# First scatter stage of a graph kernel: comparison keys spread by a TensorE product into PSUM, masks in PSUM, one pair of sum banks, table fill in one-row pieces

## The edit

The spread load of `keyall` goes out of the scatter stage. In its place a small DMA brings the two digits of the group's keys to two partitions, and a TensorE product with the constant matrix `places` (128 in its first row, 1 in its second) writes the 512 keys to all partitions of PSUM bank 6. VectorE's comparison reads them there. The mask `later` is copied once to PSUM bank 7, and the count of repeats reads it there. To free these banks the group sums use banks 4 and 5 for every group, where before two pairs took turns. The fill of `node1` writes the same rows with another assignment of rows to partitions, so that every contiguous piece is one row of 768 bytes, where it was eight rows (6 KB).

The diff, cut to its core; left out are names, counts of constants, and the last small fill, which is changed in the same way:

```diff
@@ -104,6 +104,8 @@
         digits = sb("digits", [P, CH])
+        places = sb("places", [P, P], F16)
+        digit_rows = sb("digit_rows", [P, 2, GS], F16)
...
@@ -199,7 +202,8 @@
         b_index, b_src = sem("b_end_index_ready"), [sem(f"b_src_rows_gathered{b}") for b in range(2)]
-        b_dst, b_hilo, b_keyall = ([sem(f"b_{n}_loaded{b}") for b in range(2)] for n in ("dst_rows", "digits", "keys"))
+        b_dst, b_hilo, b_rows = ([sem(f"b_{n}_loaded{b}") for b in range(2)] for n in ("dst_rows", "digits", "digit_rows"))
+        b_keys, s_masks = sem("b_keys_spread"), sem("later_mask_copied")
         b_stats, b_moments, b_negmean = sem("b_stats"), sem("b_moments"), sem("b_means_negated")
@@ -352,9 +356,9 @@
-                        sp.wait_ge(b_same, g - 1)
-                    sp.dma_start(keyall[:, b, :], keyrow[bass.ds(g, 1), :].to_broadcast([P, GS])).then_inc(b_keyall[b], 16)
-                    sp.dma_start(node1[bass.ds(g * FILL, FILL), :].rearrange("(p r) f -> p r f", p=P), blank[:])\
+                        sp.wait_ge(b_keys, g - 1)
+                    sp.dma_start(digit_rows[0:2, b, :], hilorow[bass.ds(g, 1)].rearrange("g d m -> (g d) m")).then_inc(b_rows[b], 16)
+                    sp.dma_start(node1[bass.ds(g * FILL, FILL), :].rearrange("(r p) f -> p r f", p=P), blank[:])\
                         .then_inc(s_filled, 16)
...
@@ -465,7 +469,9 @@
             pool.memset(ones[:], 1.0).then_inc(s_pool_const, 1)
-            pool.wait_ge(s_pool_const, 8)
+            pool.iota(placei[:], pattern=[[0, P]], base=P, channel_multiplier=1 - P).then_inc(s_pool_const, 1)
+            pool.memset(digit_rows[:], 0.0).then_inc(s_pool_const, 1)
+            pool.wait_ge(s_pool_const, 10)
             pool.affine_select(out=ident[:], in_=ident[:], compare_op=ALU.not_equal, fill=1.0, base=0,
@@ -473,6 +479,7 @@
             pool.tensor_copy(digits[:], digiti[:]).then_inc(s_pool_const, 1)
+            pool.tensor_copy(places[:], placei[:]).then_inc(s_pool_const, 1)
@@ -681,7 +688,7 @@
                         last = act.activation(summed[:, b, 2 * c:2 * c + 2, 0:F],
-                                              bank[4 + 2 * b + c][:].rearrange("p (s f) -> p s f", s=2)[:, :, 0:F],
+                                              bank[4 + c][:].rearrange("p (s f) -> p s f", s=2)[:, :, 0:F],
                                               ACT.Copy)
...
@@ -921,12 +928,12 @@
                 def repeated(g, b, uses):
-                    dve.wait_ge(b_keyall[b], 16 * uses)
+                    dve.wait_ge(b_keys, g + 1)
                     if before(g, 2):
                         dve.wait_ge(b_mm, g - 1)
                     for s in range(4):
-                        last = dve.tensor_scalar(same[:, b, s, s * P:GS], keyall[:, b, s * P:GS],
+                        last = dve.tensor_scalar(same[:, b, s, s * P:GS], bank[6][:, s * P:GS],
                                                  keys[:, 1, s, bass.ds(g, 1)], None, ALU.is_equal)
@@ -934,7 +941,7 @@
                     for s in range(4):
-                        last = dve.tensor_tensor_reduce(masked[:, s, s * P:GS], same[:, b, s, s * P:GS], later[:, 0:GS - s * P],
+                        last = dve.tensor_tensor_reduce(masked[:, s, s * P:GS], same[:, b, s, s * P:GS], bank[7][:, 0:GS - s * P],
                                                         1.0, 0.0, ALU.mult, ALU.add, repeats[:, b, s:s + 1])
@@ -986,8 +993,11 @@
                                       table[:, c, 0, 4:CH, :], ALU.subtract).then_inc(s_table, 1)
+                dve.wait_ge(s_table, 2)
+                dve.tensor_copy(bank[7][:], later[:]).then_inc(s_masks, 1)
                 upper_digits(1, 1, 1)
                 lower_digits(0, 0)
+                dve.wait_ge(s_masks, 1)
                 repeated(0, 0, 1)
...
@@ -1180,6 +1190,13 @@
+                def spread_keys(g, b, uses):
+                    pe.wait_ge(b_rows[b], 16 * uses)
+                    if before(g, 1):
+
+                        pe.wait_ge(b_same, g)
+                    pe.matmul(bank[6][:], places[:], digit_rows[:, b, :], start=True, stop=True).then_inc(b_keys, 1)
+
                 def transposes(g, b):
@@ -1201,11 +1218,12 @@
                     pe.wait_ge(b_msg, g + 1)
-                    if before(g, 2):
-                        pe.wait_ge(b_copied, g - 1)
+                    if before(g, 1):
+
+                        pe.wait_ge(b_copied, g)
                     for i in range(4):
                         for j in range(i + 1):
-                            o = bank[4 + 2 * b + i // 2][:, (i % 2) * 256:(i % 2) * 256 + F]
+                            o = bank[4 + i // 2][:, (i % 2) * 256:(i % 2) * 256 + F]
                             last = pe.matmul(o, same[:, b, j, i * P:(i + 1) * P], group_msg[:, b, j, 0:F],
@@ -1214,6 +1232,7 @@
                         transposes(g + 1, 1 - b)
+                        spread_keys(g + 1, 1 - b, uses + b)
                         degrees(g + 1)
@@ -1232,6 +1251,7 @@
                 pe.wait_ge(s_table, 2)
+                spread_keys(0, 0, 1)
                 look_up(0, 0)
@@ -1313,6 +1333,7 @@
             pe.wait_ge(b_copied, G)
+            pe.wait_ge(b_repeats, G)
             for m in range(HB):
```

More of the change, by code:

```diff
@@ L129, in gnn_kernel @@
             digiti = own("digiti", [P, CH], I32)
+            placei = own("placei", [P, P], I32)
             ids_int = own("ids_int", [G, 2, EG], I32)
@@ L366, in layer1 @@
                 sweep(sp, G // 2, lambda j: [loads(j * 2 + b, b, j + 1) for b in range(2)])
-                sp.dma_start(node1[G * FILL:NR, :].rearrange("(p r) f -> p r f", p=P), blank[:, 0:GS // P, :])\
+                sp.dma_start(node1[G * FILL:NR, :].rearrange("(r p) f -> p r f", p=P), blank[:, 0:GS // P, :])\
                     .then_inc(s_filled, 16)
@@ L821, in _ @@
             dve.wait_ge(s_vprep, 7)
-            dve.wait_ge(s_pool_const, 12)
+            dve.wait_ge(s_pool_const, 15)
             def stats_of(st, s_stats, n, source):
@@ L1115, in _ @@
         def _(pe):
-            pe.wait_ge(s_pool_const, 12)
+            pe.wait_ge(s_pool_const, 15)
             pe.wait_ge(s_idsf, 1)
```

## The computation

```python
h = relu(layernorm(x))
# first layer (a graph convolution, two rounds of the same form)
fwd = segment_sum(h[src], dst, n) / max(deg_in, 1)
bwd = segment_sum(h[dst], src, n) / max(deg_out, 1)
h = relu(concat([h, fwd, bwd]) @ W1 + b1)          # "layer1" in the kernel
...                                                # "layer2": the same with W2, b2 and no relu
x = x + h
# then: layernorm, relu, segment_sum(edge_attr, dst), a three-layer MLP, x = x + result
```

## Baseline

| what | before |
|---|---|
| time, median of 3 runs | 4495.09 us (4494.81 to 4498.89) |
| profiled execution: own time, span | 4494.09 us, 4492.1 us |
| busy share of the span: PE, PEld, DVE, ACT, POOL | 84%, 72%, 69%, 49%, 74% |
| DMA, mean over the span | 171 GB/s |
| scatter stage, stretch 1060 to 1160 us: PE, DVE, ACT, POOL | 78%, 71%, 35%, 84% |
| same stretch: DMA engines' busy share, granted TensorE clock | 67%, 0.91 of full speed |

### Profiler output for the unedited kernel

The page is one execution under the profiler, slowest core; times in us unless marked ns, Lnnn a source line. Parts: engine busy times, 40 slices in busy tenths (PEclk is TensorE's granted clock), DMA queues, the critical chain, the costliest instruction groups (busy, mean ns, idle before and its releaser), DMA issues.

```text
span 4492.1 us, 96303 instructions
## 1 busy us (share of the span) xinstructions
PE 3762.5 (84%) x24326; PEld 3234.2 (72%) x24326; DVE 3118.5 (69%) x10906; ACT 2194.1 (49%) x5395; POOL 3306.0 (74%) x3155
## 2 busy tenths in 40 slices
PE   8999877777777757666767677679999999999999
PEld 5666566666666656666666666668888888888888
DVE  8999876776777752322222222279999999999998
ACT  6777633333333322222222222257777777777776
POOL 6666488888888877888888888756666666666665
PEclk9999999999989988888888888889999999999999
DMA  7889766666666657888888888866666666666664
GB/s 231 257 250 259 214 163 163 163 163 163 163 161 162 162 128 190 204 204 198 204 204 194 204 204 198 194 124 135 136 132 135 135 133 135 133 134 136 133 135 101
DMA packets 898744, 767.65 MB, mean 171 GB/s; under 512 B 193759, under 2 KB 735203, under 8 KB 898707
## 3 DMA queue, kind: packets, MB, share of 16 engines
q1 hardware_dynamic: 657234, 600.12, 43.5%
q0 software_dynamic: 241472, 167.10, 27.8%
HBM read 457.42 MB, written 309.52 MB: 171 GB/s over the span
## 4 chain that ended last, share of the span: by engine, by line
PE 38%; DMA 9%; POOL 6%; issue 5%; DVE 2%; SPq 1%; ACT 1%; DVEq 0%; ACTq 0%; POOLq 0%
PE bank L1360 8%; DMA keyall<-keyrow 5%; PE bank L1375 4%; PE bank L1373 4%; PE bank L1374 4%; DMA ends<-pre,index 4%; POOL node L561 3%; POOL ends L546 3%; PE bank L1333 2%; PE bank L1337 2%; PE bank L1334 2%; PE bank L1338 2%; PE bank L1335 2%; PE bank L1347 2%; PE bank L1349 2%
## 5 line engine op out<-in xcount | busy, mean ns | idle before, releaser
L525 POOL DMA_INDIRECT pre<-summed,rep_index x392 | 641.2, 1636 | 154.1 <-issue 115.9
L561 POOL DMA_INDIRECT node<-summed,rep_index x392 | 623.9, 1592 | 132.4 <-issue 112.8
L592 POOL TENSOR_TENSOR resid<-node_out,b3s 128x128 f32<-128x128 f32 x784 | 336.8, 460 | 486.4 <-DVE rows L1109 482.4
L760 ACT ACTIVATE small<-bank,bias_small 128x512 f32<-128x512 f32 x784 | 533.9, 681 | 109.6 <-PE bank L1338 62.4
L1021 DVE TENSOR_SCALAR same<-keyall,keys 128x512 f32<-128x512 f32 (+3 forms) x392 | 138.0, 413 | 645.8 <-DMA keyall<-keyrow 645.8
L1169 PE MATMUL bank<-upper,table 112*128 112x256 bf16 x2744 | 403.6, 318 | 202.2 <-DVE upper L912 196.1
L1062 DVE SCALAR_TENSOR_TENSOR z<-bank,bias,small 128x512 f32<-128x512 f32 x784 | 548.9, 740 | 13.2 <-ACT small L760 8.1
L1169 PEld LDWEIGHTS bank<-upper,table 112*128 112x128 bf16 x2744 | 303.2, 113 | 291.1 <-DVE upper L912 214.2
L602 POOL TENSOR_TENSOR z_lo<-z,z_hi 128x512 fp32r<-128x512 f32 x392 | 494.8, 1280 | 13.9 <-ACT z_hi L792 13.9
L715 ACT ACTIVATE endsT<-bank,b1col 128x512 f32<-128x512 f32 x98 | 67.3, 687 | 839.3 <-PE bank L1250 839.3
L546 POOL DMA_INDIRECT ends<-pre,index x392 | 381.7, 974 | 124.2 <-issue 112.1
(11 more groups left out here) (137 smaller groups left out, 9778.3 us busy)
## 6 DMA issues: line engine op xcount, KB each, us to landing
node<-blank SPq DMA_DIRECT2D x98, 768.0 KB
node_out<-node SPq DMA_DIRECT2D x196, 384.0 KB, 3.5
rows<-in_x_dram SPq DMA_DIRECT2D x196, 256.0 KB
pre<-node_out SPq DMA_DIRECT2D x196, 256.0 KB, 3.2
keyall<-keyrow SPq DMA_DIRECT2D x196, 256.0 KB, 5.2
rows<-pre SPq DMA_DIRECT2D x196, 256.0 KB, 4.5
normed<-in_x_dram SPq DMA_DIRECT2D x196, 256.0 KB, 5.3
y<-node_out SPq DMA_DIRECT2D x196, 256.0 KB
```

The lines of the kernel that those rows point to most:

```text
L525: pool.indirect_dma_start(pre1, bass.IndirectOffsetOnAxis(ap=rep_index[:, b, s:s + 1], axis=0), summed[:, b, s, 0:F], None, compute_op=ALU ...
L561: pool.indirect_dma_start(node1, bass.IndirectOffsetOnAxis(ap=rep_index[:, b, s:s + 1], axis=0), summed[:, b, s, :], None, compute_op=ALU. ...
L760: act.activation(small[:, m, :], bank[first_bank + m][:], ACT.Identity, scale=SLOPE, bias=bias_small[:, m:m + 1]).then_inc(ready, 1)
```

## Timing with the edit

The edit saved 2.3% of the run time.

| what | time, us | against the kernel before, 95% interval |
|---|---|---|
| before, median of 4 runs of the same comparison | 4496.37 | |
| with the change, median of 4 runs (4389.29 to 4393.88) | 4391.78 | ratio 0.9767, 0.9756 to 0.9779 |

The kernel got faster by 104.6 us. The profiled execution took 4389.29 us, its span is 4387.3 us. Nearly all of the difference lies in the scatter stage. GpSimd's first scatter starts at 561.75 us before and at 560.48 us after; its last one ends at 1663.45 us before and at 1558.59 us after, which is 104.9 us earlier, and the spans differ by 104.8 us. Over the whole stage the busy time of the 196 gathers fell from 275.1 to 196.1 us and that of the 392 scatters from 641.2 to 620.4 us, together by 99.8 us. Per group that is 1101.7 / 98 = 11.24 us before and 998.1 / 98 = 10.18 us after.

The account below looks back on a forecast made before the run. GpSimd was taken to bound the first layer's scatter stage. A group falling from about 11.2 to 10.1 us, plus 0.1 us for landing waits, saves 0.95 to 1.0 us over 98 groups, about 95 us: 4400 us, 4383 to 4438 in 8 of 10 cases.

Parts of the forecast that it names:

- GpSimd bounds the stage: First layer's scatter stage: scatters, gathers and 0.3 us issue gaps fill 200 us; a group takes about 11.2 us.
- The comparison shuts GpSimd out: Scatter stage: a gather starting with VectorE's SBUF-to-SBUF key comparison takes 2.06 us; input in PSUM should end the blocking.
- other VectorE work: Scatter stage: what ran beside the next gather, which took 1.00 us; the prediction did not name it further.
- The forecast sum: Scatter stage, per group: 4 x 1.57 + 2 x 1.01 + 6 x 0.3 gives 10.1 us.
- scatters that wait for the landing of those before: Scatter stage: allowance of 0.1 us for scatters waiting for the previous group's landing.
- The group before: Scatter stage, old kernel: four scatters and two gathers take about 11.2 us.
- VectorE's round: Scatter stage: VectorE's work per group, said to lengthen by 0.5 us or so and stay below 10 us.
- The fill in 1024 pieces instead of 128: Fill's DMA: time follows bytes, and dropping 256 KB of spread keys pays for the additional packets.
- The way to a slower kernel: Scatter stage's DMA: at fixed 117 ns a packet, engines bound it at 13 us a group, about 4680 us; slower 0.04.

## Looking back

### Why the prediction was right

**The main cause.** In the first layer's scatter stage GpSimd is almost never without work, and VectorE held it up: two of VectorE's instructions, while they read all of their large inputs from SBUF, lengthened the gathers and scatters beside them. With both of VectorE's reads put back from PSUM to SBUF, the key comparison and the count of repeats, the changed kernel took 4497.5 us, as the kernel before (4495.5 us), while it kept every other part of the change (the finer fill, the TensorE product, the single pair of sum banks); with both in PSUM it takes 4391.8 us. That is the whole gain of about 105 us.

**GpSimd bounds the stage, and it stays the bound.** This step held. The prediction had read it from the groups by line: scatters, gathers and their 0.3 us gaps filled the stretch of 200 us. After the change they fill it again, only with shorter instructions: 40 gathers of 1.00 us and 79 scatters of 1.59 us in 200 us, where there were 35 of 1.48 us and 71 of 1.64 us.

**The comparison shuts GpSimd out.** The prediction read this from one gather that started together with the comparison and took 2.06 us, and expected the input in PSUM to end it. This step held, and is shown: with the comparison alone put back to SBUF, and its load with it, the kernel took 4472.1 us, 80 us more than the changed one, and the 74 gathers that overlapped the comparison took 1.90 us on the mean, the others about 1.0 us. With the load put back and not read, the kernel took 4389.8 us, so the load is not the cause. From SBUF the comparison ran in 474 ns for 512 columns and 279 ns for 128, or 0.51 ns a column; from PSUM in 738 and 334 ns, or 1.05 ns a column. So the fast form was the one that held GpSimd up, and the slow form lets it run. The Trainium skill (SBUF — State Buffer, Who interferes with whom) says that VectorE in a two-port mode, which `tensor_scalar`, the operation of the comparison, can take, contends with GpSimd for a pair of ports, and that whoever issues first holds the pair for the whole instruction and blocks the other. The traces agree on the block, and not on the order: 37 of the 74 gathers had begun before the comparison and were held until about its end all the same (1.82 us on the mean), while the comparison stayed at 1.27 us. In the same page of the Trainium skill (A bandwidth-pool intuition that's wrong (but worth ruling out)) a DMA issued by GpSimd was blocked until about 115 ns after VectorE's end; 27 of those 37 ended 0.12 to 0.13 us after the comparison's end, which agrees, but the gathers that began with the comparison or within it ended only 0.74 to 0.89 us after it.

**What the prediction missed: the masks.** It put the whole hindrance down to the comparison, because the next gather, beside "other VectorE work", took 1.00 us; that work was the count of repeats. With the masks alone put back to SBUF the kernel took 4423.2 us, 31 us over the changed kernel, and the gathers that began within the count took 1.33 us on the mean. So roughly three quarters of the gain are the comparison's and one quarter the masks'. The forecast sum did not suffer, because it was made from undisturbed durations (1.57 and 1.01 us), which hold only when both are gone, and both went. For the masks' quarter the forecast was therefore lucky: the prediction gave no reason why it should be won. Had the change moved the comparison alone, the same sum would have promised 4400 us where 4423.2 us is measured, 23 us too much of a gain. The trace of the kernel before already held the counter-example, a gather beside nothing but the count (timeline, start us, duration us):

```profile
1147.10 0.69 DVE L937 CUSTOM_DVE_ANT_0 masked<-same,later 128x512 f32<-128x512 f32 x1
...
1148.26 1.22 POOL L510 DMA_INDIRECT ends<-in_x_dram,index  x1 [0.30 <-issue]
```

This gather began 1.16 us into the count and took 1.22 us; the one that misled began 1.04 us into it and took 1.00 us. A single overlap says little, since so small a difference of the start decides. Why it does is not shown. Over the whole stage of the kernel before, the gathers and scatters that overlapped the comparison were longer than 1.00 and 1.57 us by 84 us in all, and those that overlapped the count alone by 18 us.

**The sizes.** Forecast were 10.1 us a group (four scatters, two gathers, six gaps) plus 0.1 us for scatters that wait for the landing of those before; measured were 10.18 us from the first scatter to the last, with 1.58 us for a scatter and 1.00 us for a gather. The waits for landings were smaller than allowed, 4.2 us between 545 and 1525 us, or 0.04 us a group. The group before was taken as 11.2 us and was 11.24 us. The forecast's own terms give a saving of 1.0 us, and it went on with 0.95 to 1.0 us; measured is 1.06 us a group, and the kernel took 4391.8 us instead of 4400 us.

**What was expected to cost nothing cost nothing.** VectorE's round was to become longer by 0.5 us or so without becoming the bound: the comparison became longer by 0.6 us a group (1.91 instead of 1.27 us); VectorE is busy 85% of the stage and not the bound. The fill in 1024 pieces instead of 128 was said to follow bytes and not packets. It did, nearly: 25865 packets of 23.03 MB in 200 us took the queue as much of the engines' time (37.4%) as 10271 packets of 25.79 MB had before (37.5%), which is 46 ns a packet instead of 117 ns, and 52 us of engine time a MB instead of 47 us. With the old fill and the old load put back the kernel took 4389.8 us, as without. The way to a slower kernel, a fixed 117 ns for each packet, is thereby ruled out.

### What to carry to other kernels

Where GpSimd issues indirect DMAs without a pause, look in the timeline for its longer instances and at what VectorE ran beside them; how far their mean lies above the undisturbed duration, times their count, gives what can be won. It can pay to make a VectorE instruction slower, here by reading one operand from PSUM, if that frees the engine that bounds the stage. Before crediting one culprit, take several overlaps at different offsets, or put back one operand at a time.

### What was not expected of the hardware

VectorE's count of repeats runs no faster from SBUF than from PSUM (689 against 681 ns for 512 columns), and yet held GpSimd up when both of its inputs lay in SBUF: a gather that began within it took 1.40 us instead of about 1.0 us, and the kernel was 31 us slower for it. A gather that was already running when the count began was not held up (37 of them, 1.01 us on the mean), whereas the comparison from SBUF held up running ones too. The Trainium skill (SBUF — State Buffer, Who interferes with whom) says that two SBUF inputs contend with GpSimd's reads of SBUF, and infers that the making of descriptors needs the write side. The measurement shows that these indirect DMAs are not spared by that; whether it is their read of the row numbers in SBUF (`index`, `rep_index`) that waits is not shown.

TensorE's granted clock in the stage rose from 0.91 to 0.98 of the full 2.4 GHz (700 to 1400 us; a mean over times at 2.4 and at 1.2 GHz), while its busy share rose from 78% to 82%. With the comparison back in SBUF it was 0.92, with the masks back 0.94. The time did not come from it as far as the rows show: in 1000 to 1200 us 35.4 of GpSimd's 36.3 us of idle time are gaps of its own issue, and none is a wait for TensorE. What ended the lower stretches is open.
